# Moving four subtractions per sequence from VectorE to GpSimd in two cross attentions

## The chip, the cores and the metric

The kernel runs on one core of one Trainium2 chip. The metric is the device time of one execution in microseconds (us). Three executions of the kernel before took 3078.77, 3081.41 and 3085.51 us, so the median is 3081.41 us.

## What is computed

The whole kernel is a four-layer perceiver-like network on `x` (32 sequences of 32 rows of 256 features); each layer is a cross attention to a context (32 sequences of 257 rows of 192 features), a self attention and a feed-forward block. The change touches the cross attentions of layers 2 and 3 alone. Layer 3's is, cut to what matters:

```
q = (query @ Wq + bq)  split into 16 heads of 16
k = (ctx @ Wk + bk)    split the same way
v = (ctx @ Wv + bv)
attn = softmax(q k^T / 4)
out  = attn v, heads joined, @ Wo + bo
```

Layer 2's has the same form with 16 heads of 64. The context is the same 257 rows in both.

## The kernel before, in words

Twelve blocks follow one another; the two that are touched are `l2_xattn` and `l3_xattn`, and both are built from the helpers `raw_sp`, `raw_pe`, `raw_act`, `raw_dve` and `raw_pool`. Each engine's program is written out in full and in order; between engines there are semaphores alone (`wait_ge`, `then_inc`). `raw_steps` is the order that TensorE, ScalarE and VectorE share: for one sequence s after another (32 of them, `NB`) the scores of s, the weights of s - 1, the products of s - 2, and then the keys of s + 2 and the values of s. Four sequences make a tile of 128 rows (`BT` = 4). In the third step of each tile the heads of the tile before are finished (`finish`); around the fourth the queries of the next tile are made (`turn`), once ahead of the products and once after them. In layer 2 a tile's first step also projects the queries (`project`).

Keys are not projected: the queries are carried over to the space of the context, so that "keys" and "values" of a sequence are the packed context itself, 128 x 1158 numbers that SyncE loads from memory (L767), into one of three rooms. For precision each number is held as a high and a low part. ScalarE copies the context to the high part (`keys_high` L3031, `values_high` L3046), and VectorE subtracts that from the context for the low part (`keys` L3074 twice, 258 columns each; `values` L3103, 386 columns, and L3105, 256 columns of 32 rows). TensorE multiplies high with high, low with high and high with low.

A sequence goes through these steps:

- TensorE makes four banks of scores, 128 x 258 (L522), into banks 0 to 3. It waits for `keys_low` of the sequence.
- VectorE takes the four maxima from the banks (L3063), ScalarE the exponentials and their sums (L3027), VectorE the reciprocals of the sums (L3068), and GpSimd multiplies each 128 x 257 room of exponentials by its reciprocal (L3125).
- A step later TensorE transposes these weights (L2998) into banks 4, 5 and 0. Bank 0 is free for that only when the exponentials have left it. ScalarE copies the high part (L3036), VectorE makes the low part from bank and high part (L3082, L3085). Bank 0 is free for the next scores after L3085.
- Another step later TensorE multiplies values and weights into banks 6 and 7 (L522), ScalarE (L3041) and VectorE (L3096) copy them out.
- `turn` on TensorE is L3186 in layer 2 and L3317 in layer 3; ScalarE makes the high parts of the queries (L3233, L3357) and VectorE the low parts (L3266 and L3263, L3384). It uses bank 4 too, and so waits for L3082 (`weights_low`).

Two things hang on `values_low`: TensorE's products of that sequence, and SyncE's load of the context of three sequences later, into the same room. ScalarE waits for that load before `keys_high`:

```
c.sp.wait_ge(c.at("values_low", 2 * (s - 3) + 1))      # raw_sp
context_load(c, m, s, m.source)
```

On VectorE the subtractions stand at the end of a step, behind the copy of the products and ahead of the maxima of the next step. The keys of sequences 0 and 1 stand ahead of everything else (`project(0)`, `turn(0, ...)`). GpSimd has only the four multiplications of L3125 in a step.

Of the kernel before, what the change touches and what calls it, by code (L numbers as in the profile page):

```python
# [7 lines left out]
F32 = mybir.dt.float32  # L8
# [4 lines left out]
ALU = mybir.AluOpType  # L13
# [3 lines left out]
P = 128  # L17
NB, NS, D = 32, 32, 256
# [7 lines left out]
CT0, CT1, CK = 0, GE, 2 * GE  # L26
CL = CK + 2 * (DV + 1)
# [76 lines left out]
def host_layout(a):  # L104
# [143 lines left out]
    ("arc_roots", "sigmoids", "film_pieces"),  # L248
    ("mask_ready", "masked", "experts_added"),
    ("gain_ready", "queries_low", "row_maxima", "slot_rows"),  # L250
    ("keys_low", "line_maximum", "query_squares"),
    ("totals", "maximum_everywhere", "queries_spread_dve", "logits_biased"),
    ("values_low", "last_variance", "own_weights"),
    ("weights_low", "last_normal", "values_scaled"),
    ("products_by_dve", "last_features", "mean_spread_over"),
    ("context_variance", "mean_spread", "query_mask_ready"),
# [19 lines left out]
    ("query_norm", "low_pieces", "spread_by_pool"),  # L276
    ("last_rstd", "laid_by_pool"),
    ("rooms_cleared", "by_sine"),
    ("context_rstd", "regrouped_pool"),
    ("keys_norm", "queries_spread"),  # L280
    ("hidden_weights0", "expert_weights0"),
    ("hidden_weights1", "expert_weights1"),
    ("hidden_weights2", "expert_weights2"),
# [68 lines left out]
class Core:  # L352
# [44 lines left out]
    def at(self, what, i, by=1):  # L397

        if i < 0:
            return None  # L400
        s = self.named(what)
        return s, s.base + (i + 1) * by
# [223 lines left out]
def leave_tile_dve(c, t, free=(), early=5):  # L626


    v = c.dve
    if t == TILES - 1:  # L630
        v.leave()
    first = c.variances = c.variances if t else c.count("variance")
    statistics_dve(c, tile_of(c.X), t)
    if t == TILES - 1 or early and t == early:
        v.wait_ge(*free)
    if early and t == early:
        group_normal_dve(c, tile_of(c.X), first, GROUPS[0])
    if t == TILES - 1:
        for g in range(1 if early else 0, len(GROUPS)):
            group_normal_dve(c, tile_of(c.X), first + g, GROUPS[g])  # L640
        n = c.count("normal")
        c.normals = [c.at("normal", n - TILES + i) for i in range(TILES)]


def leave_pool(c):
    c.pool.leave()
    for g, tiles in enumerate(GROUPS):
        group_rstd_pool(c, c.variances + g, tiles)
# [2269 lines left out]
RAW_R = RAW_H // 4  # L2918
RAW_BANKS = 4, 5, 0
TURN_BANKS = 1, 2, 3, 4, 0, 5, 6, 7  # L2920
LOW_ROW = slice(LAST_ROWS[1], LAST_ROWS[2])
# [19 lines left out]
def raw_steps(scores, weights, turn, finish, products, project, keys, values, close):  # L2941


    for s in range(NB + 3):
        t, i = divmod(s, BT)
        if s < NB:
            scores(s)
        if 1 <= s <= NB:
            weights(s - 1)
        if i == BT - 1 and t + 1 < TILES:  # L2950
            turn(t + 1, 0)
        if i == BT - 2 and t:
            finish(t - 1, 0)
        if 2 <= s < NB + 2:
            products(s - 2)
        if i == BT - 1 and t + 1 < TILES:
            turn(t + 1, 1)
        if i == BT - 2 and t:
            finish(t - 1, 1)
        if i == 0 and t + 1 < TILES:  # L2960
            project(t + 1)
        if s + 2 < NB:
            keys(s + 2)
        if s < NB:
            values(s)
        if i == BT - 2 and t:
            close(t - 1)
# [85 lines left out]


def raw_dve(c, m, turn, project=nothing):

    v, at, B = c.dve, c.at, c.banks

    def maxima(s):
        for r in range(RAW_R):  # L3060
            i = RAW_R * s + r
            v.wait_ge(at("scores", i), at("weights_divided", i - 8))
            v.e.tensor_reduce(m.stat[i % 8][0], B[r][:, :G], AX, ALU.max, negate=True).then_inc(*v.did("maximum"))  # L3063
        for r in range(RAW_R):
            i = RAW_R * s + r
            total = m.stat[i % 8][1]
            v.wait_ge(at("exponentials", i))
            v.e.reciprocal(total, total).then_inc(*v.did("totals"))  # L3068

    def keys(s):  # L3070
        k = m.keys[s % 2]
        v.wait_ge(at("keys_high", s))
        for rows, columns in ((P, slice(CT0, CT1)), (m.second_rows, slice(CT1, CK))):
            v.e.tensor_tensor(k.low[:rows, columns], m.ctx[s % 3][:rows, columns], k.high[:rows, columns].bitcast(F32), ALU.subtract  # L3074
                              ).then_inc(*v.did("keys_low"))

    def weights_to_keys(s):
        for k, bank in enumerate(RAW_BANKS):
            v.wait_ge(at("weights_high", 3 * s + k))
            if k < 2:  # L3080
                pt = m.pt[s % 2][k]
                v.e.tensor_tensor(pt.low, B[bank], pt.high.bitcast(F32), ALU.subtract).then_inc(*v.did("weights_low"))  # L3082
            else:
                row = m.pt_last[s % 2][LOW_WEIGHT]
                v.e.tensor_tensor(row, B[bank][LOW_WEIGHT], row.bitcast(F32), ALU.subtract).then_inc(*v.did("weights_low"))  # L3085

    def finish(t, half):
        if not half:
            return
        v.wait_ge(at("output", t))  # L3090
        v.e.tensor_tensor(c.X[:, t, :], B[3][:, :D], c.X[:, t, :], ALU.add).then_inc(*v.did("added"))

    def products(s):
        t, i = divmod(s, BT)
        v.wait_ge(at("products", 2 * s + 1), at("heads", m.heads_done(t - 1)))
        v.e.tensor_copy(m.pc[1][:, :, i * NS:(i + 1) * NS], B[7].rearrange("p (h q) -> p h q", h=RAW_H)  # L3096
                        ).then_inc(*v.did("products_by_dve"))

    def values(s):
        high, low, raw = m.values[s % 2].high, m.values[s % 2].low, m.ctx[s % 3][:, CK:]  # L3100
        first = slice(0, CL - CK)
        v.wait_ge(at("values_high", s))
        v.e.tensor_tensor(low[:, first], raw[:, first], high[:, first].bitcast(F32), ALU.subtract).then_inc(*v.did("values_low"))  # L3103
        row = high[LOW_ROW, m.last]
        v.e.tensor_tensor(row, raw[LOW_ROW, m.last], row.bitcast(F32), ALU.subtract).then_inc(*v.did("values_low"))  # L3105

    for s in range(2):
        keys(s)
    project(0)
    for half in range(2):  # L3110
        turn(0, half)
    raw_steps(maxima, weights_to_keys, turn, finish, products, project, keys, values,
              lambda t: leave_tile_dve(c, t, early=0))


def raw_pool(c, m, rooms):

    g = c.pool
    for room in rooms + [v.low[:, m.last] for v in m.values]:
        g.wait_ge(g.last())  # L3120
        g.e.memset(room.bitcast(F32), 0.0).then_inc(*g.did("rooms_cleared"))
    for i in range(RAW_R * NB):
        p, total = m.p[i % 8], m.stat[i % 8][1]
        g.wait_ge(c.at("totals", i))
        g.e.tensor_scalar(p, p, total, None, ALU.mult).then_inc(*g.did("weights_divided"))  # L3125
    leave_pool(c)


# [1126 lines left out]
```

## Time and profile before

| | |
|---|---|
| median of three runs | 3081.41 us |
| the profiled execution, its own time | 3080.59 us |
| its span, first to last instruction | 3079.3 us |
| TensorE busy (matmul) | 2580.6 us, 84% |
| VectorE busy | 1764.3 us, 57% |
| ScalarE busy | 1041.3 us, 34% |
| GpSimd busy | 517.3 us, 17% |
| layer 2's cross attention | about 1833 to 2235 us of the span |
| layer 3's cross attention | about 2370 to 2729 us |

The trace names engines PE (TensorE matmul), PEld (its weight loads), DVE (VectorE), ACT (ScalarE), POOL (GpSimd) and SP (SyncE). A line of the timeline gives the start in us from the span's start, the duration of the merged instructions, engine, source line, operation, output and inputs, shape and count; in square brackets stands how long the engine sat idle before it and who ended that. A line of the waits gives who waited for whom, then the sum in us, the number of times and the longest.

### The profile page before, as it was taken

To read this page: it belongs to the slowest core of one execution; us is meant where nothing else is said; L and a number is where in the kernel's file an instruction comes from. 1 tells how busy PE (TensorE), PEld (TensorE's weight loads), DVE (VectorE), ACT (ScalarE), POOL (GpSimd) and SP (SyncE) were. 2 spreads that over 40 slices of the span, in tenths; PEclk is the share of its full clock that TensorE was granted. 3 is DMA by queue.
4 is the path that set the end of the run, shared out by engine and by line. 5 is a ranking of instruction groups with operands and counts; after the bars stand their busy time and mean duration, and the time that the engine had idled before them with its cause. 6 is when DMAs were issued, how large, how long until landed. Compare 5 with 4: busy or idle time off the path is not lost.

```text
span 3079.3 us, 45935 instructions
## 1 busy us (share of the span) xinstructions
PE 2580.6 (84%) x18425; PEld 1873.7 (61%) x18425; DVE 1764.3 (57%) x4183; ACT 1041.3 (34%) x2390; POOL 517.3 (17%) x532
## 2 busy tenths in 40 slices
PE   6999898899999788887479968999965888897794
PEld 3666656544488687554358858888833777764543
DVE  4555434476512587737741136766567777759846
ACT  2333211132210132213411115555440565624425
POOL 3222200000032100001120023233201333321000
PEclk8999997899999887897679979999986999998877
DMA  3001000222120132000077721111002111200000
GB/s 120 25 25 27 9 27 1 81 75 69 55 79 31 68 109 86 1 3 1 2 292 281 256 99 47 52 51 55 24 5 104 55 56 55 62 33 2 4 1 14
DMA packets 46725, 187.83 MB, mean 61 GB/s; under 512 B 6416, under 2 KB 20144, under 8 KB 42032
## 3 DMA queue, kind: packets, MB, share of 16 engines
q1 hardware_dynamic: 44976, 180.70, 17.2%
q0 software_dynamic: 1536, 4.20, 0.4%
q8 instruction: 146, 2.39, 0.3%
q14 instruction: 67, 0.55, 0.1%
HBM read 174.61 MB, written 9.18 MB: 60 GB/s over the span
## 4 chain that ended last, share of the span: by engine, by line
PE 66%; DVE 19%; ACT 7%; issue 5%; POOL 2%; DMA 1%; DVEq 0%; SPq 0%; POOLq 0%; ACTq 0%
PE bank L522 54%; PE bank L2998 2%; PE bank L532 1%; ACT weights L3027 1%; PE bank L662 1%; PE bank L980 1%; PE bank L2044 1%; DVE L_xattn_scratch L1987 1%; DVE L_xattn_scratch L1985 1%; PE bank L1298 1%; DVE stats L599 1%; PE bank L4061 1%; PE bank L3186 1%; ACT L_xattn_scratch L1029 1%; DVE L_xattn_parts L3384 1%
## 5 line engine op out<-in xcount | busy, mean ns | idle before, releaser
L522 PE MATMUL bank<-L_xattn_parts 128*128 128x258 f32 (+1 forms) x2304 | 414.7, 335 | 28.5 <-DVE L_xattn_parts L3384 12.8
L522 PEld LDWEIGHTS bank<-L_xattn_parts 128*128 128x128 f32 x2304 | 343.9, 193 | 83.5 <-issue 43.1
L3125 POOL TENSOR_SCALAR weights<-weights,L_xattn_scratch 128x257 f32<-128x257 f32 x256 | 234.4, 934 | 485.9 <-DVE L_xattn_scratch L3068 485.9
L522 PE MATMUL bank<-L_ffn_scratch,weights 128*128 128x512 f32 (+2 forms) x548 | 233.3, 585 | 0.0
L522 PE MATMUL bank<-L_ffn_scratch 128*128 128x128 f32 (+4 forms) x1396 | 211.5, 305 | 11.8 <-DVE L_ffn_scratch L3648 10.7
L522 PEld LDWEIGHTS bank<-L_ffn_scratch 128*128 128x128 f32 (+3 forms) x1396 | 177.0, 184 | 39.9 <-issue 17.3
L3027 ACT ACTIVATE weights<-bank,L_xattn_scratch 128x257 f32<-128x257 f32 x256 | 118.3, 473 | 200.6 <-DVE L_xattn_scratch L3063 200.5
L522 PE MATMUL bank<-weights,L_xattn_scratch 128*128 128x512 f32 (+2 forms) x420 | 173.1, 559 | 13.9 <-DVE L_xattn_scratch L1181 10.8
L522 PEld LDWEIGHTS bank<-L_ffn_scratch,weights 128*128 128x128 f32 (+1 forms) x548 | 103.9, 199 | 128.9 <-issue 128.5
L522 PE MATMUL bank<-L_ffn_more_parts,L_ffn_parts 128*128 128x512 f32 x768 | 176.5, 393 | 0.0
L522 PE MATMUL bank<-L_xattn_scratch 128*128 128x64 f32 (+3 forms) x928 | 154.1, 321 | 24.8 <-ACT L_xattn_scratch L1035 16.6
L522 PE MATMUL bank<-XT,weights 128*128 128x512 f32 (+2 forms) x544 | 165.2, 465 | 5.2 <-ACT XT L671 4.3
L522 PEld LDWEIGHTS bank<-L_ffn_more_parts,L_ffn_parts 128*128 128x128 f32 x768 | 145.6, 190 | 31.2 <-POOL L_ffn_more_parts L1779 0.7
L522 PEld LDWEIGHTS bank<-L_xattn_scratch 128*128 128x128 f32 (+1 forms) x928 | 131.3, 215 | 36.9 <-ACT L_xattn_scratch L1035 24.3
L614 POOL TENSOR_TENSOR rstd<-rstd,consts 128x4 f32<-128x4 f32 (+2 forms) x42 | 35.7, 853 | 702.6 <-DVE rstd L607 702.5
L522 PEld LDWEIGHTS bank<-XT,weights 128*128 128x128 f32 (+1 forms) x544 | 87.9, 200 | 79.6 <-issue 72.1
L522 PEld LDWEIGHTS bank<-weights,L_xattn_scratch 128*128 128x128 f32 (+1 forms) x420 | 82.2, 206 | 76.8 <-issue 59.4
L1768 DVE SCALAR_TENSOR_TENSOR X<-bank,weights,X 128x256 f32<-128x256 f32 x64 | 30.9, 483 | 148.3 <-PE bank L522 144.7
L2998 PE MATMUL bank<-consts,weights 128*128 128x128 f32 x768 | 102.2, 275 | 9.2 <-ACT weights L3027 7.9
L662 PE MATMUL bank<-consts,XN 128*128 128x128 f32 x192 | 43.6, 399 | 77.0 <-DVE XN L622 26.9
L671 ACT ACTIVATE XT<-bank 128x512 f32<-128x512 f32 x44 | 25.6, 597 | 233.7 <-PE bank L662 233.7
L1779 POOL TENSOR_TENSOR L_ffn_more_parts<-XN,L_ffn_more_parts 128x512 fp32r<-128x512 f32 x32 | 41.0, 1289 | 368.6 <-PE bank L522 272.9
(509 smaller groups left out, 4879.2 us busy)
## 6 DMA issues: line engine op xcount, KB each, us to landing
L_ffn_scratch<-in_s_Wgu SPq DMA_DIRECT2D x23, 2144.0 KB, 8.3
L_xattn_scratch<-in_ctx SPq DMA_DIRECT2D x54, 579.0 KB, 3.7
weights<-in_s_eW SPq DMA_DIRECT2D x32, 512.0 KB, 3.8
L_xattn_scratch<-in_ctx_twice SPq DMA_DIRECT2D x22, 579.0 KB, 3.8
XN<-in_s_eW SPq DMA_DIRECT2D x32, 256.0 KB, 2.8
L_xattn_scratch<-in_ctx SPq DMA_DIRECT2D x32, 193.0 KB, 2.4
weights<-in_ctx_twice SPq DMA_DIRECT2D x10, 579.0 KB, 3.7
weights<-in_ctx SPq DMA_DIRECT2D x10, 579.0 KB, 3.7
```

The source lines that it names most:

```text
L522: done = pe.e.matmul(out, lhsT=l, rhs=r, start=first and i == 0, stop=stop and i == n - 1)
L532: done = pe.e.matmul(out, lhsT=l, rhs=r, start=i == 0, stop=i == n - 1)
L599: v.e.bn_stats(c.stats[:, t, :], tile(t)).then_inc(*v.did("dve_step"))
L614: c.pool.e.tensor_tensor(c.rstd[:, of_group(tiles)], c.rstd[:, of_group(tiles)], c.const("mhalf")[:, :len(tiles)], ALU.pow).then_inc(*c.po ...
L662: done = pe.e.transpose(b[:, j * P:(j + 1) * P], src[:, t, k * P:(k + 1) * P], c.const("eye"))
L980: pe.e.matmul(B[b][:, :2 * P], lhsT=m.q4[:, k, s], rhs=m.kt[s % 2][:, k], start=False, stop=False)
L1029: a.e.activation(m.kv[s % 3][:, j], B[j], ACT.Copy).then_inc(*a.did("copied"))
L1768: v.e.scalar_tensor_tensor(out=c.X[:, t], in0=B[t][:, i * D:(i + 1) * D], scalar=m.gate_tok[:, e:e + 1], in1=c.X[:, t], op0=ALU.mult, op1= ...
L1779: g.e.tensor_tensor(piece.low, m.raw[i % 4], piece.high.bitcast(F32), ALU.subtract).then_inc(*g.did("low_pieces"))
L2998: done = pe.e.transpose(B[bank][:, r * P:(r + 1) * P], p[:, k * P:(k + 1) * P] if k < 2 else p[:, G - 1:G].to_broadcast([P, P]), c.const(" ...
L3027: a.e.activation(m.p[i % 8], B[r][:, :G], ACT.Exp, bias=nmax, accum_out=total).then_inc(*a.did("exponentials"))
L3125: g.e.tensor_scalar(p, p, total, None, ALU.mult).then_inc(*g.did("weights_divided"))
```

## The change

The subtractions for `keys_low` and `values_low` leave VectorE's program and enter GpSimd's: the keys of sequences 0 and 1 after the clearing of rooms, and then per sequence s the four multiplications of s, the keys of s + 2, the values of s. Nothing else moves. Two waits of GpSimd on its own last instruction are added around the second subtraction of the values. The semaphores keep their values, two of them in other rows of the table of shared names.

```
@@ raw_dve
-    def keys(s):
-        k = m.keys[s % 2]
-        v.wait_ge(at("keys_high", s))
-        for rows, columns in ((P, slice(CT0, CT1)), (m.second_rows, slice(CT1, CK))):
-            v.e.tensor_tensor(k.low[:rows, columns], m.ctx[s % 3][:rows, columns], k.high[:rows, columns].bitcast(F32), ALU.subtract
-                              ).then_inc(*v.did("keys_low"))
...
-    def values(s):
...
-    for s in range(2):
-        keys(s)
     project(0)
     for half in range(2):
         turn(0, half)
-    raw_steps(maxima, weights_to_keys, turn, finish, products, project, keys, values,
+    raw_steps(maxima, weights_to_keys, turn, finish, products, project, nothing, nothing,
               lambda t: leave_tile_dve(c, t, early=0))
@@ raw_pool
-    for i in range(RAW_R * NB):
-        p, total = m.p[i % 8], m.stat[i % 8][1]
-        g.wait_ge(c.at("totals", i))
-        g.e.tensor_scalar(p, p, total, None, ALU.mult).then_inc(*g.did("weights_divided"))
+
+    def keys(s):
+        k = m.keys[s % 2]
+        g.wait_ge(c.at("keys_high", s))
+        for rows, columns in ((P, slice(CT0, CT1)), (m.second_rows, slice(CT1, CK))):
+            g.e.tensor_tensor(k.low[:rows, columns], m.ctx[s % 3][:rows, columns], k.high[:rows, columns].bitcast(F32), ALU.subtract
+                              ).then_inc(*g.did("keys_low"))
+
+    def values(s):
+        high, low, raw = m.values[s % 2].high, m.values[s % 2].low, m.ctx[s % 3][:, CK:]
+        first = slice(0, CL - CK)
+        g.wait_ge(c.at("values_high", s))
+        g.e.tensor_tensor(low[:, first], raw[:, first], high[:, first].bitcast(F32), ALU.subtract).then_inc(*g.did("values_low"))
+        row = high[LOW_ROW, m.last]
+        g.wait_ge(g.last())
+        g.e.tensor_tensor(row, raw[LOW_ROW, m.last], row.bitcast(F32), ALU.subtract).then_inc(*g.did("values_low"))
+        g.wait_ge(g.last())
+
+    for s in range(2):
+        keys(s)
+    for s in range(NB):
+        for i in range(RAW_R * s, RAW_R * s + RAW_R):
+            p, total = m.p[i % 8], m.stat[i % 8][1]
+            g.wait_ge(c.at("totals", i))
+            g.e.tensor_scalar(p, p, total, None, ALU.mult).then_inc(*g.did("weights_divided"))
+        if s + 2 < NB:
+            keys(s + 2)
+        values(s)
     leave_pool(c)
```

## Rows read from the trace of the kernel before

**Rows 1.** Busy time by stretch: us, then PE, PEld, DVE, ACT, POOL, clock, DMA share, GB/s
```profile
1866.44:2212.00 345.56, 326.66 (x2568) 282.88 (x2569) 233.64 (x558) 186.41 (x476) 106.28 (x117) 1.00 0.16 49
2407.30:2711.00 303.70, 271.09 (x2414) 235.15 (x2415) 224.14 (x548) 180.41 (x469) 106.29 (x117) 0.99 0.18 56
```

**Rows 2.** Waits of PE in layer 2's steps (1860 to 2216 us)
```profile
PE bank L2998 <- ACT weights L3027: 5.6, 16, 0.6
...
PE bank L3186 <- DVE L_xattn_parts L3082: 3.5, 7, 0.5
PE bank L522 <- DVE L_xattn_parts L3085: 3.3, 1, 3.3
...
PE bank L3186 <- ACT weights L3027: 2.5, 7, 0.4
```

**Rows 3.** Waits of PE in layer 3's steps (2400 to 2715 us)
```profile
PE bank L3317 <- DVE L_xattn_parts L3082: 12.9, 7, 2.0
...
PE bank L522 <- DVE L_xattn_parts L3085: 2.7, 1, 2.7
PE bank L2998 <- ACT weights L3027: 2.3, 7, 0.4
```

**Rows 4.** Timeline of one plain step of layer 2
```profile
1948.41 2.65 PE L522 MATMUL bank<-L_xattn_parts 128*128 128x258 f32 x20
...
1949.41 0.76 DVE L3074 TENSOR_TENSOR L_xattn_parts<-L_xattn_scratch,L_xattn_parts 128x258 fp32r<-128x258 f32 x2
...
1951.12 1.42 DVE L3063 TENSOR_REDUCE L_xattn_scratch<-bank 128x1 f32<-128x257 f32 x4
1951.58 0.48 ACT L3027 ACTIVATE weights<-bank,L_xattn_scratch 128x257 f32<-128x257 f32 x1 [5.72 <-DVE L_xattn_scratch L3063]
...
1952.20 0.65 PE L2998 MATMUL bank<-consts,weights 128*128 128x128 f32 x4 [0.27 <-ACT weights L3027]
...
1952.83 3.66 POOL L3125 TENSOR_SCALAR weights<-weights,L_xattn_scratch 128x257 f32<-128x257 f32 x4 [7.35 <-DVE L_xattn_scratch L3068]
```

**Rows 5.** Timeline of layer 2's step with a turn: scores, and the copy of the weights
```profile
1971.37 2.67 PE L522 MATMUL bank<-L_xattn_parts 128*128 128x258 f32 x20
...
1976.11 1.58 ACT L3036 ACTIVATE L_xattn_parts<-bank 128x512 fp32r<-128x512 f32 x3
```

**Rows 6.** Timeline of layer 3's step with a turn, from the scores on
```profile
2541.98 3.15 PE L522 MATMUL bank<-L_xattn_parts 128*128 128x258 f32 x24
...
2544.48 1.40 DVE L3063 TENSOR_REDUCE L_xattn_scratch<-bank 128x1 f32<-128x257 f32 x4
...
2546.73 1.58 ACT L3036 ACTIVATE L_xattn_parts<-bank 128x512 fp32r<-128x512 f32 x3
...
2547.37 1.29 DVE L3082 TENSOR_TENSOR L_xattn_parts<-bank,L_xattn_parts 128x512 fp32r<-128x512 f32 x2 [0.32 <-ACT L_xattn_parts L3036]
...
2548.21 1.17 PE L3317 MATMUL bank<-XN,weights 32*128 32x128 f32 x32 [1.77 <-DVE L_xattn_parts L3082]
```

**Rows 7.** Timeline of layer 2's start: projection of the queries, and its copy
```profile
1837.25 6.13 PE L522 MATMUL bank<-XT,weights 128*128 128x128 f32 x32 [0.78 <-ACT XT L671]
...
1844.42 1.27 DVE L3253 TENSOR_SCALAR XN<-bank 128x512 f32<-128x512 f32 x2
```

**Rows 8.** Groups of POOL's instructions by shape: the subtraction of another block
```profile
L1779 POOL TENSOR_TENSOR L_ffn_more_parts<-XN,L_ffn_more_parts 128x512 fp32r<-128x512 f32 x32 | 41.0, 1289 | 368.6 <-PE bank L522 272.9 <-ACT L_ffn_more_parts L1755 95.6
```

**Rows 9.** ScalarE's keys_high in two steps of layer 3 that follow each other
```profile
2556.80 0.64 ACT L3031 ACTIVATE L_xattn_parts<-weights 128x516 fp32r<-128x516 f32 x1
...
2563.78 0.68 ACT L3031 ACTIVATE L_xattn_parts<-L_xattn_scratch 128x516 fp32r<-128x516 f32 x1
```

**Rows 10.** Loads of the context in layer 3 (2400 to 2720 us)
```profile
DMA to landing us min/median/max: 3.3/3.7/4.2
```

**Rows 11.** Timeline of layer 3's first sequence: VectorE's subtraction beside GpSimd's multiplications
```profile
2399.19 4.10 POOL L3125 TENSOR_SCALAR weights<-weights,L_xattn_scratch 128x257 f32<-128x257 f32 x4 [22.70 <-DVE L_xattn_scratch L3068]
...
2400.18 1.03 DVE L3074 TENSOR_TENSOR L_xattn_parts<-weights,L_xattn_parts 128x258 fp32r<-128x258 f32 x2 [0.36 <-ACT L_xattn_parts L3031]
```

More of the change, by code:

```diff
@@ L250 @@
     ("gain_ready", "queries_low", "row_maxima", "slot_rows"),
-    ("keys_low", "line_maximum", "query_squares"),
+    ("line_maximum", "query_squares"),
     ("totals", "maximum_everywhere", "queries_spread_dve", "logits_biased"),
-    ("values_low", "last_variance", "own_weights"),
+    ("last_variance", "own_weights"),
     ("weights_low", "last_normal", "values_scaled"),
@@ L278 @@
     ("rooms_cleared", "by_sine"),
-    ("context_rstd", "regrouped_pool"),
-    ("keys_norm", "queries_spread"),
+    ("context_rstd", "regrouped_pool", "keys_low"),
+    ("keys_norm", "queries_spread", "values_low"),
     ("hidden_weights0", "expert_weights0"),
@@ L3097, in products @@
                         ).then_inc(*v.did("products_by_dve"))
-    def values(s):
[L3100 to L3105, printed above, removed]
-    for s in range(2):
-        keys(s)
     project(0)
```

## The prediction

> **What bounds the kernel now.** I read first how busy each engine is in the two stretches that the change touches, taken between the first and the last sequences so that starting and ending stay out. GpSimd made 117 instructions in each, four per sequence, so each holds some 29 sequences: 345.56 / 29 = 11.9 us for one in layer 2 and 303.70 / 29 = 10.5 us in layer 3 [rows 1]. TensorE is busy for 326.66 of 345.56 us and for 271.09 of 303.70 us [rows 1]. So TensorE sets the pace, and no engine can give back more than its idle time there: 18.9 us and 32.6 us. Its clock was 1.00 and 0.99 of the full 2.4 GHz [rows 1]; there is no clock to win. VectorE (about 68% and 74%) and GpSimd (31% and 35%) have idle time in the mean, and what VectorE gains by less work is worth nothing unless it is TensorE that waits.
>
> Second, therefore, TensorE's waits. In layer 2: for the exponentials, ahead of the transposes into bank 0 (5.6 us in 16 waits, none over 0.6) and ahead of the turn (2.5 us), for the low parts of the weights ahead of the turn (3.5 us), and once, 3.3 us, for those of the first sequence [rows 2]. In layer 3: 12.9 us for the low parts ahead of the turn, 2.7 us once, 2.3 us for the exponentials [rows 3]. The waits between TensorE, ScalarE and VectorE inside the turn itself, which hold no subtraction that moves, are left out and stay.
>
> Third, what stands ahead of those waits. In a plain step the scores begin at 1948.41, and the first of the four banks can be done a quarter of 2.65 us later, at 1949.1. VectorE subtracts from 1949.41 and takes the first maximum at 1951.12; ScalarE, idle for 5.72 us until then, follows at 1951.58, and TensorE waits 0.27 us for it at bank 0 [rows 4]. The 1.71 us between 1949.41 and 1951.12 are what the change takes away.
>
> **The change, part by part.** It removes from VectorE four instructions for each of 2 x 32 sequences, 64 x 1.71 = 109 us of work, nearly all of it beside a busy TensorE. On the path there are these terms:
>
> Plain steps of layer 2: the maxima start up to 1.71 us sooner, and no wait for the exponentials was over 0.6 us, so all 5.6 us go [rows 2, 4].
>
> Turn of layer 2, seven times: 2.5 + 3.5 = 6.0 us, 0.86 us each [rows 2]. Here the last scores set the limit. They end at 1971.37 + 2.67 = 1974.04; from the start of a maximum to that of its exponential is 0.46 us, the exponential 0.48 us [rows 4]; so ScalarE could begin to copy weights at 1974.98, and began at 1976.11 [rows 5]. 1.13 us come off a chain that was 0.86 us late: all 6.0 us go.
>
> Turn of layer 3, seven times: the scores end at 2545.13, with 0.46 + 0.48 us the copy could start at 2546.07, and it started at 2546.73; low parts and turn followed at 2547.37 and 2548.21 [rows 4, 6]. So 0.66 us of each wait of 1.8 us go: 7 x 0.66 = 4.6 of the 12.9 us [rows 3]. What is late next is the same chain, with TensorE's own scores at its head. The 2.3 us for the exponentials go as in layer 2.
>
> The starts: ahead of layer 2's first queries VectorE now waits for a context load and subtracts the keys of two sequences before it scales the projected queries. The projection ends at 1843.38, and the two copies ran from 1844.42 to 1845.69 [rows 7]; the second can end at 1844.0: 1.6 us. Of the single wait of 3.3 us [rows 2] the same chain as at the turn gives 1.1 us. For layer 3's single wait of 2.7 us [rows 3] I take nothing (ends 0 and 2.7): GpSimd's first multiplications end at 2403.29 [rows 11], the subtractions and a load of 3.7 us [rows 10] come behind them, and ScalarE's next exponentials would be queued behind the copy that waits for that load.
>
> Sum: layer 2 5.6 + 6.0 + 1.6 + 1.1 = 14.3 us, layer 3 4.6 + 2.3 = 6.9 us, together **21.2 us**.
>
> What it adds, on GpSimd: per sequence subtractions of 258, 258, 386 and 256 columns. No such shape is in the trace. The nearest operation is another block's subtraction of 512 columns, 1289 ns [rows 8]. By columns alone the four cost 1.29 x 1158 / 512 = 2.9 us; if width counted for nothing, 4 x 1.29 = 5.2 us. The row nearest in width is the multiplication of 257 columns, 3.66 / 4 = 0.92 us [rows 4], which gives three times 0.92 and some 1.1 for 386 columns, 3.9 us. I take 3.4 us, an estimate between 2.9 and 3.9, and keep 2.9 and 5.2 as ends. GpSimd then works 3.66 + 3.4 = 7.1 us in a step that lasts 10.5 or 11.9: room enough in the mean.
>
> Its order adds waits, too. The subtractions wait for ScalarE's two copies at the end of step s, and the multiplications of s + 1 are queued behind them. Those need the reciprocals, which come only after the fourth maximum, and TensorE transposes their result a whole step later, behind the next scores; a delay of 1 to 2 us is covered by that step. TensorE needs the low keys at the start of step s + 2 and the low values in its products: covered by a step as well.
>
> The narrower thing is a ring: low values on GpSimd, SyncE's load into the freed room (3.7 us [rows 10]), ScalarE's `keys_high`, and GpSimd again. In layer 3 behind the turn two `keys_high` are 6.98 us apart [rows 9]. The ring needs 0.64 for the copy [rows 9], 3.4 and 3.7: 7.7 us, 0.8 us more. ScalarE then waits 0.8 us, and its next exponentials with it; but these could start up to 1.71 us sooner than before, and the last of them follows the last scores anyway. I cost it at nothing on that cover; the ends are in the second rival.
>
> Against the profiled execution the sum gives 3080.59 - 21.2 = 3059.4 us. The median of the runs lies 0.8 us above that execution: 3060.2, and I say **3060 us**.
>
> **The rivals.** *More than the sum*: if the maxima's delay, and not the scores, was all there is in the listed waits, every one goes: 5.6 + 3.5 + 3.3 + 2.5 + 12.9 + 2.7 + 2.3 = 32.8 us [rows 2, 3], and 1.6 at the start: 3047 us. Against it stand the ends of the scores in the turns.
>
> *The ring decides*: with subtractions of 5.2 us it needs 9.5 us against 6.98, ScalarE is 2.5 us late, 0.8 beyond the 1.71. In the second short step GpSimd, with 3.66 + 5.2 = 8.8 us against 7.0, falls another 1.8 us behind. That is 2.6 us in each of layer 3's seven tiles, 18 of the 21 us: 3078 us at this end, about 3075 on the way there. For it: the ring is tight already at my own price. Against it: the row for 257 columns lies well under 1.29 us.
>
> *Contention, slower than before*: GpSimd and VectorE disturb each other. Once in the trace a subtraction ran beside multiplications, and both took longer: two subtractions 1.03 instead of 0.76 us, four multiplications 4.10 instead of 3.66, which is one of 0.92 us made 1.48 times as long [rows 4, 11]. If the four new instructions suffer this at their upper price, they take 5.2 x 1.48 = 7.6 us, and GpSimd 11.3 us a sequence. It decides from where GpSimd exceeds layer 3's 10.5 us, that is from 6.8 us for the four; here it adds 32 x 0.8 = 26 us and takes the gain: 3107 us. Against it: beside VectorE's work on banks the multiplications kept their 3.66 us [rows 4], and after the change VectorE has in these stages only work with a bank as one input, or a single input from SBUF.
>
> The Trainium skill (Perfetto Trace Analysis, Optimizing Scalar/DVE Operations) speaks against the change: GpSimd and VectorE share an SBUF read port, so that moving work between the two might not help; by that rule the third rival would hold. The same notes, the Trainium skill (SBUF — State Buffer, Who interferes with whom), narrow it to VectorE instructions with two SBUF inputs or in a two-port mode; by this page the change ends the only contention here, and the sum stands. The trace agrees with the narrower form so far as its one overlap shows [rows 11].
>
> **How the numbers follow.** About 0.2%, 6.2 us, is what a measurement of this kernel can tell from no change. The forecast has a chance of 0.67, more than the sum 0.08, the ring 0.16 (about half of it still more than 6.2 us faster), contention 0.09. Faster: 0.67 + 0.08 + 0.07 = 0.82; same 0.09; slower 0.09. The range goes from the first rival's 3047 to 3077, nearly the slow end of the second; contention and a remainder of the ring are left out. The forecast's own range is 3052 to 3070.
>
> **What would show it.** Right: TensorE's waits for exponentials at bank 0 gone in both layers, none for low parts ahead of layer 2's turn, about 1.2 us left of each in layer 3; the first maximum right behind the first scores; new GpSimd lines for keys and values of about 0.8, 0.8, 1.0 and 0.8 us; ScalarE's `keys_high` waiting about 1 us for a load in the short steps. Wrong: TensorE waiting for GpSimd, for low keys or for exponentials that follow a late load; new instructions of 1.3 us or more; multiplications longer than 0.92 us.

## The result and the profile after

| | before | after |
|---|---|---|
| median | 3080.09 us (4 runs) | 3048.78 us (4 runs) |
| lowest and highest | 3078.15, 3085.51 us | 3039.26, 3051.8 us |
| the profiled execution, its own time | 3080.59 us | 3049.56 us |

The ratio of after to before is 0.9883 (95% interval 0.9867 to 0.99), which on 3081.41 us is 3045 us (3040 to 3051). The change makes the kernel faster by some 31 us by the two medians and by 36 by the ratio, where 21 were forecast. The sign and the mechanism were right; the size was not: 3045 us lies beyond the fast end of the stated range, 3047.

The profiled executions differ by 31.0 us. Each block opens with its transposes of the normalised input (L662), so its length can be read between two such rows. These are from TensorE's timelines of before and after: first the beginning of layer 2's cross attention, the block behind it, the beginning of layer 3's and the block behind that.

Before:

```profile
1832.82 3.65 PE L662 MATMUL bank<-consts,XN 128*128 128x128 f32 x16 [26.47 <-DVE X L2890]
...
2236.30 3.50 PE L662 MATMUL bank<-consts,XN 128*128 128x128 f32 x16 [1.80 <-DVE XN L622]
...
2370.38 2.58 PE L662 MATMUL bank<-consts,XN 128*128 128x128 f32 x11 [12.56 <-DVE X L3663]
...
2730.22 3.91 PE L662 MATMUL bank<-consts,XN 128*128 128x128 f32 x16 [1.79 <-DVE XN L622]
```

After:

```profile
1831.49 3.31 PE L662 MATMUL bank<-consts,XN 128*128 128x128 f32 x16 [26.15 <-DVE X L2890]
...
2211.48 3.50 PE L662 MATMUL bank<-consts,XN 128*128 128x128 f32 x16 [1.80 <-DVE XN L622]
...
2345.55 2.58 PE L662 MATMUL bank<-consts,XN 128*128 128x128 f32 x11 [12.58 <-DVE X L3669]
...
2700.75 3.91 PE L662 MATMUL bank<-consts,XN 128*128 128x128 f32 x16 [1.80 <-DVE XN L622]
```

Layer 2's block takes 380.0 instead of 403.5 us, **23.5 us less** (14.3 forecast). Layer 3's takes 355.2 instead of 359.8, **4.6 us less** (6.9 forecast). What lies between them is the same (134.1 us both times), and 2.9 us come from parts that the change does not touch. That is noise: in the thirteen traces of this case, of kernels that do not differ ahead of it, layer 2's block began anywhere from 1818.2 to 1839.3 us. So single blocks are compared below, and medians only beside them.

First the mechanism. VectorE's waits for TensorE's scores ahead of the maxima, before (1866 to 2216 us) and after (1861 to 2187 us):

```profile
DVE L_xattn_scratch L3063 <- PE bank L522: 1.1, 3, 0.5
...
DVE L_xattn_scratch L3062 <- PE bank L522: 15.9, 77, 1.3
```

Before, the maxima came late and found their scores ready; after, VectorE stands ready and waits for the scores. The first maximum started 1951.12 - 1948.41 = 2.71 us behind the start of its scores before [rows 4] and 1939.74 - 1938.85 = 0.89 us after.

TensorE's waits in the steps after, which answer to [rows 2, 3]; first layer 2 (1855 to 2190 us), then layer 3 (2375 to 2690 us); the columns are the sum in us, the times and the longest:

```profile
PE bank L522 <- DVE L_xattn_parts L3077: 2.4, 1, 2.4
PE bank L3192 <- DVE L_xattn_parts L3074: 0.2, 1, 0.2
...
PE bank L3323 <- DVE L_xattn_parts L3074: 8.3, 7, 1.7
...
PE bank L522 <- DVE L_xattn_parts L3077: 1.9, 1, 1.9
PE bank L2998 <- POOL weights L3128: 0.9, 2, 0.6
```

(L3062, L3067, L3074, L3077, L3088, L3128, L3192 and L3323 of after are L3063, L3068, L3082, L3085, L3096, L3125, L3186 and L3317 of before; L3390 was L3384.) The waits for exponentials are gone from the list in both layers, and those for the weights' low parts ahead of layer 2's turn too, but for 0.2 us. In layer 3 12.9 us for low parts became 8.3, which is 4.6 us less, as forecast to the tenth. The waits inside the turn, for L3390 and L3088, were to stay and did (10.6 and 6.1 us). The two waits for GpSimd's multiplications belong to layer 3's second sequence and stood there before too (1.3 us).

GpSimd's instructions in layer 2's steps after, by shape; then us and mean ns, and the idle time ahead of them (the new instructions read from one of two sorts of room, so each has two rows; the rest of the groups are left out):

```profile
L3128 POOL TENSOR_SCALAR weights<-weights,L_xattn_scratch 128x257 f32<-128x257 f32 x118 | 108.1, 934 | 51.5 <-DVE L_xattn_scratch L3067 50.6
L3116 POOL TENSOR_TENSOR L_xattn_parts<-L_xattn_scratch,L_xattn_parts 128x386 fp32r<-128x386 f32 x20 | 18.7, 936 | 3.9 <-ACT L_xattn_parts L3046 3.9
L3109 POOL TENSOR_TENSOR L_xattn_parts<-L_xattn_scratch,L_xattn_parts 128x258 fp32r<-128x258 f32 x20 | 13.8, 691 | 46.9 <-ACT L_xattn_parts L3031 46.9
L3109 POOL TENSOR_TENSOR L_xattn_parts<-L_xattn_scratch,L_xattn_parts 64x258 fp32r<-64x258 f32 x20 | 13.7, 686 | 0.0
L3119 POOL TENSOR_TENSOR L_xattn_parts<-L_xattn_scratch,L_xattn_parts 32x256 fp32r<-32x256 f32 x20 | 13.5, 677 | 1.6
```

The four new instructions cost 0.69 + 0.69 + 0.94 + 0.68 = 3.0 us a sequence, near the lower end of the 2.9 to 5.2 that stood in the prediction. The multiplications kept their time (a mean of 934 ns; 0.92 us before [rows 4]).

### The profile page after: what moved, and what is told of

Read it like the earlier page. It is cut to its first block, busy times and chain, and to the rows that moved or that the text cites. A ratio compares the mean times of both kernels' runs of the same rounds, so it can differ in the third digit from the quotient of the medians.

```text
span 3048.3 us, 45997 instructions
## 1 busy us (share of the span) xinstructions
PE 2582.6 (85%) x18425; PEld 1890.6 (62%) x18425; DVE 1669.7 (55%) x3927; ACT 1064.9 (35%) x2390; POOL 699.4 (23%) x788
## 4 chain that ended last, share of the span: by engine, by line
PE 70%; DVE 16%; ACT 5%; issue 4%; POOL 2%; DMA 2%; SPq 0%; DVEq 0%; POOLq 0%; ACTq 0%
PE bank L522 57%; PE bank L2998 2%; PE bank L532 1%; PE bank L662 1%; PE bank L980 1%; PE bank L2044 1%; PE bank L3192 1%; PE bank L1298 1%; DMA L_xattn_scratch<-in_ctx 1%; PE bank L4067 1%; DVE stats L599 1%; DVE L_attn_scratch L3928 1%; PE bank L1886 1%; PE bank L3323 1%; DMA L_xattn_scratch<-in_ctx_twice 1%
## 5 line engine op out<-in xcount | busy, mean ns | idle before, releaser
L522 PEld LDWEIGHTS bank<-L_xattn_parts 128*128 128x128 f32 x2304 | 353.0, 198 | 77.5 <-issue 35.1
L3128 POOL TENSOR_SCALAR weights<-weights,L_xattn_scratch 128x257 f32<-128x257 f32 x256 | 234.5, 934 | 115.7 <-DVE L_xattn_scratch L3067 113.9
L522 PE MATMUL bank<-L_ffn_scratch 128*128 128x128 f32 (+4 forms) x1396 | 211.5, 305 | 11.9 <-DVE L_ffn_scratch L3654 10.7
L522 PE MATMUL bank<-L_xattn_scratch 128*128 128x64 f32 (+3 forms) x928 | 163.5, 334 | 22.8 <-ACT L_xattn_scratch L1035 16.0
L522 PEld LDWEIGHTS bank<-L_xattn_scratch 128*128 128x128 f32 (+1 forms) x928 | 138.7, 226 | 35.2 <-ACT L_xattn_scratch L1035 23.6
L3062 DVE TENSOR_REDUCE L_xattn_scratch<-bank 128x1 f32<-128x257 f32 x256 | 107.2, 424 | 54.4 <-PE bank L522 52.6
L662 PE MATMUL bank<-consts,XN 128*128 128x128 f32 x192 | 43.9, 401 | 76.7 <-DVE XN L622 26.9
```

Source lines behind the costliest of these rows:

```text
L522: done = pe.e.matmul(out, lhsT=l, rhs=r, start=first and i == 0, stop=stop and i == n - 1)
L662: done = pe.e.transpose(b[:, j * P:(j + 1) * P], src[:, t, k * P:(k + 1) * P], c.const("eye"))
```

## Where the gain was larger: one tile of layer 2

A tile of four sequences, from the scores of one turn step to those of the next, took 1971.37 - 1923.15 = 48.22 us before and 45.51 after, 2.71 less. TensorE's timeline shows where. Before, the places at which transposes or the turn held the next matmuls:

```profile
1923.15 2.67 PE L522 MATMUL bank<-L_xattn_parts 128*128 128x258 f32 x20
1925.66 1.69 PE L2998 MATMUL bank<-consts,weights 128*128 128x128 f32 x12
1927.70 1.16 PE L3186 MATMUL bank<-XN,weights 64*128 64x128 f32 x16 [0.35 <-ACT weights L3027]
1929.37 1.16 PE L3186 MATMUL bank<-XN,weights 64*128 64x128 f32 x16 [0.51 <-DVE L_xattn_parts L3082]
1930.46 3.52 PE L522 MATMUL bank<-L_xattn_parts 128*128 128x512 f32 x14
...
1939.72 1.03 PE L2998 MATMUL bank<-consts,weights 128*128 128x128 f32 x8
1941.19 0.65 PE L2998 MATMUL bank<-consts,weights 128*128 128x128 f32 x4 [0.43 <-ACT weights L3027]
1941.60 3.48 PE L522 MATMUL bank<-L_xattn_parts 128*128 128x512 f32 x14
...
1950.89 1.03 PE L2998 MATMUL bank<-consts,weights 128*128 128x128 f32 x8
...
1952.60 6.22 PE L522 MATMUL bank<-L_xattn_parts 128*128 128x512 f32 x34
1958.66 1.62 PE L2998 MATMUL bank<-consts,weights 128*128 128x128 f32 x12
```

After, the same places:

```profile
1915.36 2.67 PE L522 MATMUL bank<-L_xattn_parts 128*128 128x258 f32 x20
1917.87 1.47 PE L2998 MATMUL bank<-consts,weights 128*128 128x128 f32 x12
1919.27 2.34 PE L3192 MATMUL bank<-XN,weights 64*128 64x128 f32 x32
1921.55 3.51 PE L522 MATMUL bank<-L_xattn_parts 128*128 128x512 f32 x14
...
1930.82 1.47 PE L2998 MATMUL bank<-consts,weights 128*128 128x128 f32 x12
1932.05 3.48 PE L522 MATMUL bank<-L_xattn_parts 128*128 128x512 f32 x14
...
1941.35 1.47 PE L2998 MATMUL bank<-consts,weights 128*128 128x128 f32 x12
1942.57 5.91 PE L522 MATMUL bank<-L_xattn_parts 128*128 128x512 f32 x34
1948.32 1.47 PE L2998 MATMUL bank<-consts,weights 128*128 128x128 f32 x12
...
1960.87 2.67 PE L522 MATMUL bank<-L_xattn_parts 128*128 128x258 f32 x20
```

The reader is to compare starts, not brackets. In the middle step the transposes and the next products start 1952.60 - 1950.89 = 1.71 us apart before and 1.22 after: 0.49 us saved, where the bracket of before said 0.27 [rows 4]. The missing 0.22 can be seen in the rows: before, the wait cuts the twelve transposes into rows of 1.03 and 0.65 us [rows 4], 1.68 together, and after they take 1.47 in one row. When nothing holds them, matmuls start before the listed end of the ones ahead of them: after, the products begin at 1942.57 while the row of transposes ends at 1941.35 + 1.47 = 1942.82. When a matmul is held, its overlap with the one ahead is lost as well, and no bracket counts it. The Trainium skill (Perfetto Trace Analysis, Tensor Engine Instruction) says that the profiler computes TensorE's end times from the instruction's size; the row that ends after its successor began agrees.

A second part has no bracket at all. The merged group of 34 and the transposes behind it lie 1958.66 - 1952.60 = 6.06 us apart before and 5.75 after, and the transposes of 1958.66 last 1.62 instead of 1.47: short waits inside merged rows. Taken matmul by matmul, the first of the 20 scores in the group of 34 starts 0.48 us behind the last product, and 0.23 after; it needs bank 0, and VectorE's L3085 was done with that bank at 1956.04, just ahead of the scores' start at 1956.19.

Over one tile the starts give 0.64 + 0.48 (turn) + 0.65 + 0.49 (the two steps behind it) + 0.31 + 0.16 (without a bracket) = 2.73 us, the whole of the 2.71. The brackets give 0.35 + 0.51 + 0.43 + 0.27 = 1.56. Priced by the starts, before's own trace had the yardstick: behind the first sequence, with nothing in the way, the products of before follow the transposes after 1.23 us:

```profile
1870.24 1.47 PE L2998 MATMUL bank<-consts,weights 128*128 128x128 f32 x12
1871.47 5.91 PE L522 MATMUL bank<-L_xattn_parts 128*128 128x512 f32 x34
```

## Experiments

Theory A is in each expectation the account that I held at that point. Its parts are that VectorE's maxima had been late by the subtractions ahead of them, that this alone held TensorE, that a wait costs more than its listed idle time, and that layer 3 gives part of its gain back because the scores behind a turn run at a lower clock. The letters of the rivals are told in the expectations.

**One layer at a time** (`l2_only`, `l3_only`). `keys` and `values` stand in both programs and each layer takes one of them:

```
@@ raw_dve
+    keys = nothing if m.keys_low == "keys_low_pool" else keys
+    values = nothing if m.values_low == "values_low_pool" else values
@@ l2_xattn_memory (l2_only; l3_only the other way round)
+    m.keys_low = "keys_low_pool"
+    m.values_low = "values_low_pool"
```

> Change in layer 2 alone. In the trace of the changed kernel layer 2's cross attention is 23.5 us shorter than before, though the idle time that the trace of before lists in front of TensorE's instructions gave only 14.3 us. Theory A (a wait costs TensorE more than the listed idle time, since matmuls that follow without a wait overlap their predecessors): 3080 - 23.5 = 3056 us here, with 45.5 us for a tile of four sequences instead of 48.2. Rival B (the 14.3 us were right and the rest of the profiled 31 us is the clock of other blocks, which differs from run to run): 3066 us.

> Change in layer 3 alone. Predicted were 6.9 us; the trace of the changed kernel has this block 4.6 us shorter. Theory A: the waits give some 10 us, but the scores behind the turn run at a lower granted clock (4.4 instead of 3.1 us) in most tiles, which takes half of it back: 3075 us, and such slow scores in most tiles here too. Rival B (clock of other blocks): anything from 3073 to 3080 us, with no more slow scores than the one of before.

Measured: layer 2 alone 3058.07 us, ratio 0.9923 (0.9907 to 0.994); layer 3 alone 3076.28 us, 0.9981 (0.9966 to 0.9995). Layer 2's block took 379.7 us in the first, the same as with both layers changed, and its tile 1960.41 - 1914.91 = 45.50 us. So some four fifths of the gain are layer 2's, and the two parts add up to about the whole (25 + 6 us). In the second, six of the seven groups of scores behind a turn were slow, as theory A had it.

**Half of the subtractions** (`keys_only`, `values_only`). The same switch, per sort of subtraction and in both layers.

> Only the two subtractions for the keys go to GpSimd, the two for the values stay on VectorE ahead of the maxima (0.97 of 1.71 us). Theory A (once the maxima come as early as the scores allow, nothing more is to be had; the waits in the plain steps go with the first 0.3 to 0.6 us, in the turns the scores' end sets the limit after 0.7 to 1.1 us): 0.74 us sooner gives nearly the whole gain, 24 to 30 us, 3052 to 3058 us. Rival F (the gain goes with the work that leaves VectorE): 0.74 / 1.71 of 31, 13 us, 3068 us.

> Only the two subtractions for the values go to GpSimd; VectorE keeps 0.76 us for the keys ahead of the maxima. Theory A: nearly the whole gain, 26 to 31 us, 3050 to 3056 us. Rival F: 0.95 / 1.71 of 31, 17 us, 3064 us.

Measured: 3066.16 us (0.9944, 0.9929 to 0.996) and 3065.51 us (0.9948, 0.9929 to 0.9966). Theory A as I had put it fell: I had expected that the first half would bring most of the gain, since the listed waits were short. Rival F (13 and 17 us) came nearest: each half brings some 17 us. Layer 2's block is 391.1 and 391.3 us, 12 of the 23.5 us each. (In the tile below the keys give 1.51 and the values 1.84 of the 2.71 us; the block's start gains with the keys alone.) The tile, against VectorE's time for the subtractions that are left (1.71 in all, 0.76 of it the keys [rows 4]):

| left on VectorE | none | keys, 0.76 us | values, 0.95 us | both, 1.71 us |
|---|---|---|---|---|
| tile of layer 2, us | 45.51 | 46.38 | 46.71 | 48.22 |
| its brackets, us | 0.96 | 1.38 | 1.63 | 2.51 |

The tile grows faster than its brackets all the way, which is what the reading by starts says. Layer 3's block is 352.9 and 352.8 us in these two kernels, shorter than with the whole change (355.2): only two and three of its seven groups of scores behind a turn were slow there, against five.

**The subtractions stay on VectorE, but behind the maxima** (`dve_later`). If their place in front of the maxima was all, GpSimd would not be needed.

```
+    def weights_and_low_parts(s):
+        weights_to_keys(s)
+        if s + 2 < NB:
+            keys(s + 2)
+        values(s)
-    raw_steps(maxima, weights_to_keys, turn, finish, products, project, keys, values,
+    raw_steps(maxima, weights_and_low_parts, turn, finish, products, project, nothing, nothing,
```

> The subtractions stay on VectorE, but stand behind the maxima and the low parts of the weights of the next step. Theory A (only their place ahead of the maxima cost anything, not the load on VectorE): most of the gain without GpSimd, 3050 to 3058 us. Rival C (VectorE itself must be relieved, since low values now come 4 to 5 us later and the context loads with them, and the queries' low parts queue behind the subtractions in the turn): 3068 us or more, ScalarE's copy of the keys waiting several us for loads.

Measured: 3168.65 us, ratio 1.0273 (1.0253 to 1.0294). "The order alone is enough" fell for this place, and its rival C (3068 us or more) held, 100 us beyond the least that it had named; other places behind the maxima were not tried. ScalarE's and TensorE's waits in layer 2's steps (1866 to 2240 us):

```profile
ACT L_xattn_parts L3031 <- DMA L_xattn_scratch<-in_ctx_twice: 76.2, 16, 6.8
ACT L_xattn_parts L3031 <- DMA weights<-in_ctx_twice: 26.4, 6, 6.7
...
PE bank L2998 <- ACT weights L3027: 27.1, 11, 3.1
```

Before, ScalarE waited for no load there. With the low values late, SyncE's load is late, ScalarE stands at `keys_high` up to 6.8 us with the next exponentials queued behind it, and TensorE waits for those. So the ring that the prediction described (low values, load, `keys_high`, low parts) is real; the change escapes it since GpSimd makes the low parts early enough.

**The ring with a slower GpSimd** (`pool_twice`). Three of the four new subtractions are made twice, one behind the other, with the same result; GpSimd needs some 2.3 us more per sequence by the rows above (0.69 + 0.69 + 0.94).

```
+            for again in range(2):
+                if again:
+                    g.wait_ge(g.last())
+                g.e.tensor_tensor(k.low[:rows, columns], m.ctx[s % 3][:rows, columns], k.high[:rows, columns].bitcast(F32), ALU.subtract
+                                  ).then_inc(*g.did("keys_low" if again else "rooms_cleared"))
```

> Changed kernel with each subtraction but the last of GpSimd made twice, one after the other: some 5.4 us instead of 3.0 in a step. Theory G (the ring of low values, load and ScalarE's copy becomes the bound; the run with late low values on VectorE lost 86 us by it): ScalarE waits 2 to 3 us for loads in the short steps, layer 3 loses 10 to 20 us and layer 2 up to 10, 3058 to 3078 us. Rival H (GpSimd has room in the mean, 9.1 of 10.2 us, and the short steps are made good in the long ones): 3047 to 3052 us.

Measured: 3086.85 us, ratio 1.002 (1.0004 to 1.0035): the whole gain is gone. ScalarE's and TensorE's waits in layer 3 (2376 to 2752 us):

```profile
ACT L_xattn_parts L3031 <- DMA L_xattn_scratch<-in_ctx: 61.8, 16, 7.2
...
ACT L_xattn_parts L3031 <- DMA weights<-in_ctx: 19.1, 5, 4.6
...
PE bank L2998 <- ACT weights L3027: 9.1, 12, 1.2
...
PE bank L2998 <- POOL weights L3135: 4.6, 9, 0.6
```

The waits for exponentials are back, now behind a late load, and there are nine for GpSimd's own multiplications. GpSimd itself stands idle for 46.6 us in the same stretch, waiting for ScalarE's `keys_high`: so it is the ring that sets the pace, and not GpSimd's own work. Layer 3's block takes 376.4 us (after 355.2), layer 2's 394.0 (380.0). This is the rival "the ring decides" made to happen: at 5.3 us per sequence, about its price of 5.2, it takes 14 us in layer 2 and 21 in layer 3, more than the 28 that the change brought in the two blocks, more than I expected of this run, and more of layer 3 than the 18 us that the prediction had worked out. That rival had counted layer 3 alone.

**Layer 3's scores behind a turn** (`fill_both`, `fill_small`, and three kernels on one chip: `after_again`, `fill_before`, `fill_again`). Of after's seven groups of scores right behind a turn five take 4.4 to 5.5 us, where before had one such group (4.63) and six of 3.1. One turn of after:

```profile
2519.65 1.17 PE L3323 MATMUL bank<-XN,weights 32*128 32x128 f32 x32 [1.11 <-DVE L_xattn_parts L3074]
...
2525.15 1.10 PE L3323 MATMUL bank<-XN,weights 32*65 32x128 f32 x32 [0.88 <-DVE L_xattn_scratch L3088]
2527.77 4.40 PE L522 MATMUL bank<-L_xattn_parts 128*128 128x258 f32 x24 [1.52 <-DVE L_xattn_parts L3390]
```

And the granted clock of the stretch up to these scores and of the scores (the columns of [rows 1]):

```profile
2520.00:2527.70 7.70, 5.37 (x77) 4.08 (x70) 4.73 (x9) 3.95 (x8) 1.59 (x2) 0.97 0.00 0
2527.77:2532.20 4.43, 4.43 (x26) 4.43 (x27) 2.92 (x6) 3.12 (x9) 2.95 (x4) 0.68 0.01 4
```

TensorE works 5.37 of 7.70 us there at 0.97 of 2.4 GHz, and gets 0.68 in the next 4.4 us: part of them at 1.2 GHz. The fillers multiply a constant with a room of the input (`XT`) into bank 1, whose content the scores then overwrite, put where TensorE is idle for 0.88 and 1.52 us. `fill_both` has two and three of 512 columns:

```
@@ l3_xattn_pe, turn
+        if half and t:
+            for i in range(2):
+                pe.wait_ge(free[1])
+                pe.e.matmul(B[1], lhsT=c.const("eye"), rhs=c.XT[:, 0, :HALF], start=True, stop=True)
         for g in range(RAW_R):
             pe.wait_ge(free[TURN_BANKS[RAW_R * half + g]])
...
+        if half and t:
+            for i in range(3):
...
```

> The changed kernel, with idle-time matmuls on TensorE in layer 3's turn (two ahead of its second half, three behind it, into a bank that the next scores overwrite; they leave the result as it is). Theory A (the slow scores come from the idle time in the turn): the scores behind the turn take 3.1 us in all tiles, some 6 us gained on the changed kernel, 3042 us. Rival D (the clock falls for a reason that lies elsewhere, or the matmuls delay the turn): the scores stay at 4.4 us, 3048 us or more.

Measured: 3061.66 us (0.9939, 0.9921 to 0.9956), a miss. The scores fell to 3.44 us, but the fillers were longer than the gaps: from the turn's second half to the scores 3.31 us passed instead of 2.62. `fill_small` has one and two of 256 columns:

> Changed kernel with shorter idle-time matmuls in layer 3's turn, one of 256 columns ahead of its second half and two behind it, which fit into the waits of 0.88 and 1.52 us. The longer ones overran the waits (turn to scores 3.3 instead of 2.6 us), but the scores behind took 3.4 instead of 4.4 us. Theory A: scores of 3.1 us in all tiles and no overrun, some 6 us gained on the changed kernel, 3042 us. Rival D: scores of 4.4 us stay, 3048 us.

Measured: 3042.08 us, ratio 0.987 (0.9848 to 0.9892), with all scores at 3.1 us and layer 3's block at 345.8 us, 9.4 under after's. Since after's own runs spread by 12 us, the next three ran on one chip:

> The changed kernel again, for one chip with the two that follow. Both theories: ratio 0.988 to 0.990 to the kernel before; layer 3's block (first to last of its steps, as in the first profile) 355 us, with most of the seven groups of scores behind a turn at 4.4 us instead of 3.1.

> The kernel before with the small fillers in layer 3's turn step and nothing else. Theory A (fillers give back only what the clock's fall behind a turn costs): before has one slow group of scores of seven, so 0 to 2 us are won, 3078 to 3082. Rival K (the fillers speed layer 3's turn by themselves, whatever the change does): 8 to 10 us are won, 3070 to 3072.

> The changed kernel with the small fillers, beside the changed kernel on one chip. Theory A: 6 to 9 us under it, no slow group of scores behind a turn, layer 3's block 346 to 349 us. Rival (what the first run of the fillers won was a difference between chips): the same time as the changed kernel within 2 us.

| | median (runs) | ratio to before | layer 3's block |
|---|---|---|---|
| `after_again` | 3047.49 us (6) | 0.9891 (0.987 to 0.9912) | 355.6 us |
| `fill_again` | 3043.74 us (4) | 0.9878 (0.9853 to 0.9902) | 345.8 us |
| `fill_before` | 3084.64 us (12) | 1.0007 (0.9994 to 1.002) | 362.0 us |

The same turn in `fill_again`:

```profile
2522.33 0.59 PE L3320 MATMUL bank<-XT,consts 128*128 128x256 f32 x2
2523.37 1.10 PE L3327 MATMUL bank<-XN,weights 32*65 32x128 f32 x32 [0.45 <-DVE L_xattn_scratch L3088]
2524.40 1.13 PE L3336 MATMUL bank<-XT,consts 128*128 128x256 f32 x4
2525.99 3.12 PE L522 MATMUL bank<-L_xattn_parts 128*128 128x258 f32 x24 [0.46 <-DVE L_xattn_parts L3398]
```

The fillers shorten layer 3's block by 9.8 us where the scores had been slow, and not where they had not been: in the kernel before the block does not get shorter (362.0 against 359.8; in two of its turns the products inside the turn were the slow ones, 5.08 instead of 3.52 us). In `after_again` all seven groups of scores were slow, 4.37 to 4.62 us, and what they took beyond 3.12 sums to 9.7 us, the whole of the 9.8. So what the fillers give back is the clock. In the whole time less is to be seen: the medians differ by 3.7 us and the runs overlap, so the expected 6 to 9 us are shown for the block, not for the kernel. The two medians of this version are the lowest that were measured.

## Why the prediction was right, and where it was wrong

**What bounds the kernel**: right. TensorE set the pace before and sets it after, and VectorE's place in front of the maxima was what held it; `keys_only` and `values_only` show the dose.

**Plain steps and turn of layer 2, 5.6 + 6.0 us**: the step that failed. "All 5.6 us go" and "all 6.0 us go" were right, and the waits did go. But the sums were taken from the listed idle time, and a listed wait was not the whole of the delay: 11.6 us were forecast and 23.49 - 2.56 - 1.25 = 19.7 measured (what the next point names taken off). The missing 8 us are the overlap of matmuls that a wait destroys, and the waits inside merged rows: seven tiles at 2.73 us by the starts make 19.1. In the turn the chain of copies had been worked out rightly: the prediction found 1.13 us to gain, and the starts show 0.64 + 0.48 = 1.12. The mistake was to cap it at the 0.86 us that the rows listed.

**Starts**: 1.6 us were forecast for layer 2's, and 1858.78 - 1832.82 = 25.96 us from the block's first transposes to the second scores became 1854.89 - 1831.49 = 23.40, which is 2.6. The term had taken the end of the projection, 1843.38 [rows 7], as the limit that stays. But that projection ran at a granted clock of 0.60; after it ran at 1.00 and was done 2.3 us sooner, and VectorE copied its result at once. With the keys on VectorE a quicker projection does not help, since VectorE still waits for the context's load: in `fill_before` and `values_only` it took 3.81 us too, and the stretch 27.24 and 26.50 us; in `keys_only` it is 23.27. So the start was worth 2.6 us against this execution and more against others. The first wait of layer 2 gave 7.66 - 6.41 = 1.25 us by the starts (1.1 forecast). Layer 3's start, costed at nothing between ends of 0 and 2.7, gave 1.2: from the block's first transposes to the scores behind the single wait 2407.30 - 2370.38 = 36.92 us before and 35.71 after (34.24 in `after_again`, where the first scores took 6.03 instead of 7.51 us; the single wait was 1.95 us in both).

**Turn of layer 3, 0.66 us each**: right. The scores of a turn step and the turn were 2548.21 - 2541.98 = 6.23 us apart [rows 6] and are 2519.65 - 2514.08 = 5.57.

**Exponentials in layer 3, 2.3 us**: the same fault as in layer 2. From the scores behind a turn to those of the next turn step a tile took 2583.30 - 2556.34 = 26.96 us before and takes 26.04 in `fill_again` (26.02 in after's one tile whose scores kept the clock): 0.92 us per tile against 0.33 listed.

**What was left out**: that a turn at which TensorE waits can cost clock behind it. The prediction read a granted clock of 0.99 and took it as a constant; after, it was 0.95 in layer 3's steps. Layer 3 without that is 14.0 us shorter (359.8 to 345.8), twice the 6.9 forecast; 9.4 of it were taken back. The two errors nearly cancel in layer 3, which is why its 4.6 looks like a modest miss.

**GpSimd's price**: 3.0 against 3.4 us, inside its bounds. **The ring**: costed at nothing on the cover of the maxima's lead, and that held. After, ScalarE waits 11.9 + 1.1 us for loads in layer 2's steps and 13.3 in layer 3's, and in the steps none of it is listed as a wait of TensorE. At layer 3's start it is as the prediction had feared: ScalarE stands 5.96 us for a load with the exponentials queued behind it, and where it shows at TensorE at all it is small: in after nothing is listed, since the scores there ran at a granted clock of 0.50 (2381.26 to 2386.50 us) and were late themselves, and in `after_again` one wait of 1.0 us. `pool_twice` and `dve_later` show what it costs when the cover is gone.

**Contention**: refuted. The multiplications take 934 ns (0.92 us before), beside a VectorE that now reads banks. The Trainium skill's narrower rule (SBUF — State Buffer, Who interferes with whom), that a VectorE instruction with at most one input in SBUF, outside the two-port modes, does not disturb GpSimd, agrees with that number; its broad caution (Perfetto Trace Analysis, Optimizing Scalar/DVE Operations), that moving work between the two might not help, does not decide here. Two slips of a tenth in the prediction's sums (5.2 x 1.48 is 7.7, and 1845.69 - 1844.0 is 1.7) change none of this.

**More than the sum** came out nearest in us, but not by its mechanism: it had every listed wait go, and layer 3's 8.3 us ahead of the turn stayed.

## What to carry to other kernels

Price a wait of TensorE by the distance between two starts, against the same two rows at a place where nothing held them, and not by the idle time that a row lists; short waits inside merged rows have no bracket at all. When work is moved from a busier engine to an emptier one, look for the load that waits for its result: here 2.3 us more per sequence on GpSimd, which still had idle time, took the whole gain through a late load and an engine that works in order. After a change that removes waits, compare the durations of the same matmuls as well as the waits: a lower clock can take a good part back, and a few small matmuls in the gap can return it.

## What was not expected of the hardware

The scores behind layer 3's turn were slow five times of seven after and once before, though the idle times inside the turn were the same (0.88 and 1.52 us) and the one ahead of it had shrunk from 1.77 to 1.11 us. With 0.59 + 1.13 = 1.7 us of small matmuls in these gaps the granted clock of layer 3's steps was 0.99 (2382 to 2678 us in `fill_again`) where after had 0.95 in nearly the same stretch. That work in the gaps keeps the clock is shown in two kernels; why less waiting ahead of the turn lost it more often is not. Of seven groups one was slow before, two in `keys_only`, three in `values_only`, six in `l3_only`, five in after and all seven in `after_again`; and in before with fillers the clock fell twice inside the turn.

GpSimd's subtractions depended on which of the three rooms their input lay in. The names of the rows do not separate them: `L_xattn_scratch` stands for two rooms, and its 691 and 936 ns are means over both. Taken one by one in layer 2, every third sequence, the one in the first room, took 0.73 to 0.75 us for 128 x 258 and 1.00 to 1.02 for 386 columns, and the other two rooms 0.64 to 0.65 and 0.86 to 0.87, though one of them lies in the same space as the slow one. Why is not known. A 64-row subtraction took as long as one of 128 rows (686 against 691 ns).
